# Scores split around wg, gathers before scatters, earlier loads of u, and 47 routed tiles

### What does this kernel compute?

```python
x = x + _layernorm(_L0_attn_ref(_layernorm(x), wq, wk, wv, wg, wo))
x = x + _layernorm(_L0_ffn_ref(_layernorm(x), ...))
...
# _L0_attn_ref
q, k = _rope(q), _rope(k)
retention = jnp.einsum('bhsd,bhtd->bhst', q, k) / math.sqrt(Dh)
retention = retention * decay_matrix[None]
out = jnp.einsum('bhst,bhtd->bhsd', retention, v)
return (out * jax.nn.silu(x @ wg.T)) @ wo.T
...
# _L0_ffn_ref
h1 = jnp.einsum('td,edi->tei', xf, We1) + be1
h3 = jnp.einsum('td,edi->tei', xf, We3) + be3
yo = jnp.einsum('tei,eid->ted', jax.nn.silu(h1) * h3, We2) + be2
y = jnp.einsum('te,ted->td', combine, yo)
z = jax.nn.silu(xf @ ws1 + bs1) * (xf @ ws3 + bs3) @ ws2 + bs2
return y + z
```

### What was edited?

- `attend` is split: the first half of the scores of an own tile is computed between the two halves of wg, the second half after the transposes of the next tile's input and before the rest. VectorE takes the first two masks before it adds u, the last two after it, LN3's statistics after that, and m before the state's R_bd.
- GpSimd computes g of a tile before LN3's rstd of the tile before; the first two pieces of the shared weights are issued before g of the last tile.
- In the routed tiles GpSimd issues the weight gather of tile j + 4 before the scatter of tile j.
- 47 routed tiles run instead of 48. (4,096 pairs over 16 experts need at most 47 tiles.)
- u has 14 buffers instead of 8. Tiles 4 to 9 of it are loaded once routed tile 44 is done, so ten are loaded before the scatters are awaited, where it was four.

```diff
+NJ = NRT - 1
...
             sp.wait_ge(s_su3, 32)
             for t in range(4):
                 u_load(t)
+            sp.wait_ge(s_y, 2 * (NRT - LANES + 1))
+            for t in range(4, 10):
+                u_load(t)
             for r in range(4):
-                sp.wait_ge(s_ysc[r], 16 * len(range(r, NRT, 4)))
+                sp.wait_ge(s_ysc[r], 16 * len(range(r, NJ, 4)))
...
-                if 2 <= t and t + 2 < NT:
-                    u_load(t + 2)
+                if 2 <= t and t + 8 < NT:
+                    u_load(t + 8)
...
                     rsqrt(4 + (t - 1) % 2, s_nmr2)
+                if t == NT - 1:
+                    pool.wait_ge(s_oq, 2 * NT)
+                    pool.wait_ge(s_ok, 2 * NT)
+                    shared_piece(0)
+                    shared_piece(1)
+                if t < NT:
+                    pool.wait_ge(s_oge, 2 * t + 2)
+                    if t > 0:
+                        pool.wait_ge(s_m, 2 * t)
+                    pool.tensor_tensor(g_bf.ap().rearrange("p (h d) -> p h d", d=DH),
+                                       g_f.ap().rearrange("p (h d) -> p h d", d=DH),
+                                       dco_sb[:, t, :][:, :, None].broadcast_to([128, H, DH]), ALU.mult).then_inc(s_gbf, 1)
+                if t > 0:
                     pool.wait_ge(s_var3, t)
...
-            for j in range(NRT):
+            for j in range(NJ):
                 k = tile_at(j)
+                if j + 4 < NJ:
+                    pool.wait_ge(s_y, 2 * (j + 1))
+                    pool.wait_ge(s_wg[j % LANES], 16 * (j // LANES + 1))
+                    weights(j + 4)
                 pool.wait_ge(s_ye0, j + 1)
                 pool.wait_ge(s_ye1, j + 1)
...
-                if j + 4 < NRT:
-                    pool.wait_ge(s_y, 2 * (j + 1))
-                    pool.wait_ge(s_wg[j % LANES], 16 * (j // LANES + 1))
-                    weights(j + 4)
...
-                pe.wait_ge(s_tbe, tuse["k", t])
-                if t > 0:
-                    pe.wait_ge(s_ap, 2 * t)
-                scores(0)
+                if part == 0:
+                    pe.wait_ge(s_tbe, tuse["k", t])
+                    if t > 0:
+                        pe.wait_ge(s_ap, 2 * t)
+                    scores(0)
+                    return
+                pe.wait_ge(s_msk, 4 * t + 2)
+                scores(1)
                 pe.wait_ge(s_rbd, 2 * t + 2)
...
                 values(0)
                 values(1)
-                scores(1)
...
                     half("wg", xf, bank_pair(t, 4)[hf], hf).then_inc(s_og, 1)
+                    if hf == 0:
+                        attend(t, 0)
...
-                attend(t)
+                attend(t, 1)
...
+                if t < NT:
+                    mask(0)
+                    mask(1)
                 if t > 0:
                     xt = xtile[:, (NPT + t - 1) % XR, :]
                     dve.wait_ge(s_ap, 2 * t)
                     dve.tensor_add(xt, xt, ap_f[:, :]).then_inc(s_u, 1)
+                if t < NT:
+                    mask(2)
+                    mask(3)
+                if t > 0:
                     dve.wait_ge(s_u, t)
...
                     moments((xt[:, 0:512], xt[:, 512:1024]), 6 + (t - 1) % 2, t, s_bn3, s_var3)
...
```

More of the change, by code:

```diff
@@ L220, in build_nc, with u_at @@
     Yb = nc.alloc_sbuf_tensor_at("Yb", [128, 4, D], F32, offset=at(Xln2_fm))
-    uring = nc.alloc_sbuf_tensor_at("uring", [128, 8, D], F32, offset=at(Xln2_fm))
-    A.off = ffn_base
+    u_buf = [nc.alloc_sbuf_tensor_at("u_a", [128, 4, D], F32, offset=at(Xln2_fm) + 16384),
+             nc.alloc_sbuf_tensor_at("u_b", [128, 6, D], F32, offset=at(wring[0])),
+             nc.alloc_sbuf_tensor_at("u_c", [128, 4, D], F32, offset=at(Xln2_fm))]
+    A.off = at(wring[1])
     ya = A.alloc("ya", [128, YR, D], F32)
     yb = A.alloc("yb", [128, YR, D], F32)
+    assert A.off <= at(Xg)
+    A.off = at(wring[3])
     acc = A.alloc("acc", [128, 2, D], F32)
     obuf = A.alloc("obuf", [128, 3, D], F32)
-    assert A.off <= at(Xg)
+    assert A.off <= at(wring[3]) + 2 * WROW
+    def u_at(t):
+        n = t % 14
+        if n < 4:
+            return u_buf[0][:, n, :]
+        return u_buf[1][:, n - 4, :] if n < 10 else u_buf[2][:, n - 10, :]
     pT = nc.alloc_psum_tensor("pT", [128, 8, 128], BF16)
@@ L309, in build_nc @@
         s_z, s_zr, s_acc, s_yl = sem("z_mm"), sem("z_read"), sem("acc_ready"), tuple(sem(f"ld_y{i}") for i in range(YR))
-        s_ul = tuple(sem(f"ld_u{i}") for i in range(8))
+        s_ul = tuple(sem(f"ld_u{i}") for i in range(14))
         s_bn4, s_var4, s_nmr4, s_ap4 = sem("ln4_bn"), sem("ln4_var"), sem("ln4_nmr"), sem("ln4_applied")
@@ L361, in u_load @@
             def u_load(t):
-                if t >= 8:
-                    sp.wait_ge(s_out, t - 7)
-                sp.dma_start(out=uring[:, (t + 4) % 8, :], in_=xscr_t[:, t, :]).then_inc(s_ul[t % 8], 16)
+                if t >= 14:
+                    sp.wait_ge(s_out, t - 13)
+                sp.dma_start(out=u_at(t), in_=xscr_t[:, t, :]).then_inc(s_ul[t % 14], 16)
             sp.wait_ge(s_su3, 32)
@@ L404, in _, with shared_piece @@
             wx3 = wxbf.rearrange("r (c d) -> r c d", d=D)
+            def shared_piece(c):
+                cs = slice(c * 256, (c + 1) * 256)
+                pool.dma_start(out=ws1[:, :, cs], in_=wshr[:, 0:8, cs]).then_inc(s_ws13[c], 16)
+                pool.dma_start(out=ws3[:, :, cs], in_=wshr[:, 8:16, cs]).then_inc(s_ws13[c], 16)
             def expert_cast(e):
@@ L437, in _ @@
                 if t == NT - 1:
[L438 to L443, removed]
+                    shared_piece(2)
+                    shared_piece(3)
                 if t == NT:
@@ L446, in _ @@
                     pool.dma_start(out=ws2[:, :, :], in_=wshr[:, 16:24, :]).then_inc(s_ws2, 16)
-                if t < NT:
-                    pool.wait_ge(s_oge, 2 * t + 2)
-                    if t > 0:
[L450 to L453, removed]
             off = bass.IndirectOffsetOnAxis
@@ L490, in _ @@
                                         bounds_check=last_y, oob_is_err=False).then_inc(s_ysc[j % 4], 16)
-                if j + 4 < NRT:
-                    pool.wait_ge(s_y, 2 * (j + 1))
-                    pool.wait_ge(s_wg[j % LANES], 16 * (j // LANES + 1))
-                    weights(j + 4)
-                if j + 5 < NRT:
+                if j + 5 < NJ:
                     pool.wait_ge(s_xgT, j + 3)
@@ L572, in wo_half, with attend @@
                 half("wo", xf, bank_pair(t + 1, 2)[hf], hf).then_inc(s_wo, 1)
-            def attend(t):
+            def attend(t, part):
                 sb, ob = bank_pair(t, 5), bank_pair(t, 6)
@@ L760, in _ @@
             tokens_T(0)
-            for j in range(NRT):
+            for j in range(NJ):
                 up(j)
-                if j + 1 < NRT:
+                if j + 1 < NJ:
                     tokens_T(j + 1)
@@ L767, in _ @@
                 h_T(j)
-            down(NRT - 1)
+            down(NJ - 1)
             pe.wait_ge(s_ws2, 16)
@@ L887, in _ @@
                     y_half(j - 1)
-            y_half(NRT - 1)
+            y_half(NJ - 1)
             for t in range(NT + 1):
@@ L1014, in _, with mask @@
                         scaled_v(k, v_tm[:, :], bank_pair(t, 3)[k], vdo_sb[:, t, :]).then_inc(s_ove, 1)
+                if t < NT:
+                    sb, ob = bank_pair(t, 5), bank_pair(t, 6)
+                def mask(g4):
+                    dve.wait_ge(s_sc, 4 * t + g4 + 1)
+                    dve.tensor_tensor(masked[:, g4, :].rearrange("p (h n) -> p h n", n=128),
+                                      sb[g4 % 2].rearrange("p (h n) -> p h n", n=128), cm4, ALU.mult).then_inc(s_msk, 1)
+                if t < NT:
+                    mask(0)
+                    mask(1)
                 if t > 0:
@@ L1024, in _ @@
                     continue
[L1025 to L1039, removed]
                 dve.wait_ge(s_gbf, t + 1)
@@ L1046, in _ @@
                                       ALU.mult).then_inc(s_m, 1)
+                if t + 1 < NT:
+                    dve.wait_ge(s_st, t + 1)
+                    dve.wait_ge(s_o, 4 * t + 1)
+                    for r in range(2):
+                        dve.tensor_tensor(R_bd[r * 64:(r + 1) * 64, :, r * 64:(r + 1) * 64], R0[r * 64:(r + 1) * 64, :, :],
+                                          pR[r * 64:(r + 1) * 64, :].rearrange("p (j d) -> p j d", d=DH), ALU.add).then_inc(s_rbd, 1)
             def shared_h(c):
@@ L1235, in _ @@
                     dve.wait_ge(s_ap4, t)
-                    dve.wait_ge(s_ul[(t - 1) % 8], 16 * ((t - 1) // 8 + 1))
-                    dve.tensor_tensor(obuf[:, (t - 1) % 3, :], obuf[:, (t - 1) % 3, :], uring[:, (t + 3) % 8, :],
+                    dve.wait_ge(s_ul[(t - 1) % 14], 16 * ((t - 1) // 14 + 1))
+                    dve.tensor_tensor(obuf[:, (t - 1) % 3, :], obuf[:, (t - 1) % 3, :], u_at(t - 1),
```

### Where does the old version spend its time?

One profiled execution on the slowest core, in us unless ns is written; L12 is line 12 of the kernel. 1 busy time (PEld: TensorE's weight loads), 2 busy tenths in 40 slices (PEclk: granted clock), 3 DMA queues, 4 the chain that ended last, 5 costly groups with the idle time before them and its releaser, 6 DMA issues.

```text
span 1456.4 us, 23220 instructions; the slowest of 8 cores (1423.9 to 1456.4 us)
## 1 busy us (share of the span) xinstructions
PE 1258.4 (86%) x7907; PEld 631.0 (43%) x7907; DVE 852.1 (59%) x1348; ACT 409.9 (28%) x468; POOL 328.3 (23%) x537
## 2 busy tenths in 40 slices
PE   0669999999998999999999688998978897998873
PEld 0335555555554545454544343444434443444221
DVE  0548888888887887788787636522212212222697
ACT  0212222222222334344434231122222322232122
POOL 0201111111110222212221400103334434342232
PEclk9989999999999999999999888999899989999997
DMA  9988988989764287567755891258577459563896
GB/s 185 205 195 109 154 149 144 160 145 157 144 131 58 67 121 115 114 131 115 120 99 103 120 176 31 91 205 301 174 242 263 145 182 335 168 215 110 276 326 263
DMA packets 56097, 238.28 MB, mean 164 GB/s; under 512 B 13791, under 2 KB 22367, under 8 KB 50736
## 3 DMA queue, kind: packets, MB, share of 16 engines
q0 software_dynamic: 29552, 153.19, 53.3%
q1 hardware_dynamic: 24128, 75.22, 15.6%
q10 hardware_dynamic: 2304, 8.39, 1.4%
HBM read 360.56 MB, written 96.47 MB: 314 GB/s over the span
## 4 chain that ended last, share of the span: by engine, by line
PE 59%; DMA 17%; DVE 10%; issue 5%; SPq 5%; POOL 2%; ACT 1%; DVEq 0%; POOLq 0%; ACTq 0%
PE pS L516 15%; DMA wring<-wxbf,widx 9%; PE pA L516 7%; PE pB L516 7%; PE pS L733 4%; PE pT L511 3%; DMA ws<-wshr 3%; DMA xtile<-x_pre 3%; PE pS L679 3%; PE pO L516 2%; DMA yb<-ysc 2%; PE pKT L516 2%; PE pA L733 2%; PE pB L733 2%; PE pO L754 2%
## 5 line engine op out<-in xcount | busy, mean ns | idle before, releaser
L390 POOL TENSOR_SCALAR ve<-mv 128x1 f32<-128x1 f32 x112 | 36.2, 323 | 727.4 <-DVE mv L920 727.2
L516 PE MATMUL pS<-wvT,xlnfm 128*128 128x512 bf16 x848 | 194.0, 382 | 0.0
L516 PEld LDWEIGHTS pS<-wvT,xlnfm 128*128 128x128 bf16 x848 | 81.4, 99 | 89.3 <-issue 3.0
L516 PE MATMUL pA<-wkT,xlnfm 128*128 128x512 bf16 x424 | 101.7, 383 | 1.4 <-ACT xlnfm L799 1.4
L516 PE MATMUL pB<-wkT,xlnfm 128*128 128x512 bf16 x424 | 100.2, 379 | 0.0
L733 PE MATMUL pS<-wring,XgT 128*128 128x512 bf16 x384 | 97.4, 399 | 0.0
L488 POOL DMA_INDIRECT ysc<-Yb,ydst x48 | 48.3, 1006 | 201.7 <-DVE Yb L1201 190.8
L917 DVE BATCH_NORM_STATS2 bnb<-xtile 128x6 f32<-128x512 f32 x80 | 55.1, 689 | 56.9 <-DMA vdec_sb<-vdec 39.4
L792 ACT ACTIVATE xln_bf<-xtile,nmr,rstd 128x1024 bf16<-128x1024 f32 x64 | 78.8, 1233 | 12.0 <-POOL nmr L395 12.0
L1208 DVE TENSOR_TENSOR htm<-pB,h 128x512 bf16<-128x512 f32 x24 | 16.6, 692 | 109.3 <-PE pB L733 109.3
L459 POOL DMA_INDIRECT wring<-wxbf,widx x48 | 48.7, 1014 | 127.0 <-DVE tokx L1193 75.7
(11 more groups left out here) (328 smaller groups left out, 2429.4 us busy)
## 6 DMA issues: line engine op xcount, KB each, us to landing
wxbf<-wexp POOLq DMA_DIRECT2D x16, 3072.0 KB, 31.2
xtile<-x_pre SPq DMA_DIRECT2D x48, 512.0 KB, 15.0
xtile<-x_own SPq DMA_DIRECT2D x16, 512.0 KB, 4.0
xscr<-xtile SPq DMA_DIRECT2D x16, 512.0 KB, 14.2
uring<-xscr SPq DMA_DIRECT2D x16, 512.0 KB, 22.6
ya<-ysc SPq DMA_DIRECT2D x16, 512.0 KB, 22.0
yb<-ysc SPq DMA_DIRECT2D x16, 512.0 KB, 23.1
out<-obuf ACTq DMA_DIRECT2D x16, 512.0 KB, 8.3
```

Source lines behind the costliest of these rows:

```text
L516: last = pe.matmul(bank, xf[:, ch * 128:(ch + 1) * 128], wT[wname][:, ch, hf * 512:(hf + 1) * 512], start=(ch == 0), stop=(ch == 7))
```

### How long did it take before?

| | us |
|---|---|
| before, median of 3 | 1470.13 (1462.07 to 1511.96) |
| the profiled execution | 1457.93 |
| its span, slowest core (core 5) | 1456.4 |
| TensorE busy, whole span | 1258.4 (86%) |
| 443 to 835 us (own tiles): TensorE busy, VectorE busy | 355.73, 307.29 |
| 985 to 1345 us (routed tiles): TensorE busy, DMA share | 316.68, 0.65 |
| 1345 to 1420 us (final stretch): VectorE busy, DMA share | 57.98, 0.92 |

### What was expected?

Three stretches had three limits: TensorE-VectorE mask handoffs in own tiles, weight-gather waits in routed tiles, transfers in the final stretch. 10 + 15 + 6 (tile left out) + 7 = 38 us, from 1470 to 1432 us, range 1408 to 1456.

### Faster or slower?

The kernel now needs 1.3% less time.

| | before | after |
|---|---|---|
| median, us | 1466.55 (4 runs, 1462.07 to 1511.96) | 1443.85 (4 runs, 1442.2 to 1446.88) |
| profiled execution, us | 1457.93 | 1442.2 |
| span of the slowest core (core 5), us | 1456.4 | 1440.5 |
| median span of cores 0 to 3, of 4 to 7, us | 1445.5, 1453.9 | 1405.6, 1417.3 |

Medians are of all runs; the ratio leaves disturbed runs out. It is 0.9868 with the 95% interval 0.9838 to 0.9898: faster by 1.3%, some 19 us. The cores gained unequally: core 3 went from 1444.3 to 1389.2 us, the slowest one, core 5, only from 1456.4 to 1440.5, and core 0 not at all (1423.9 and 1423.4).

What follows compares the result with a forecast made beforehand.

Steps and rivals of the forecast that it cites:

- the 15 us that were forecast for it: Routed tiles: gathers issued ahead of scatters take 1.8 us off each of 13 waits, 23 us, counted as 15.
- The prediction's path: Routed tiles: the gather needs only the end of the down matmuls, not the scatter; 1.8 us off a wait.
- The rival: Gathers limited by bytes, not start, and VectorE's order holding own tiles at their old pace: about 1458 us; no separate chance.
- the own tiles, "10 us in all": 16 own tiles: TensorE loses mask waits of about 1.7 us a tile; 0.6 kept as VectorE is shared, 10 us.
- The final stretch, "7 us": From about 1348 us to the end: six u transfers fewer at 1.8 us would save 11 us, VectorE caps it at 7.
- The tile left out, 6 us: Routed tiles: one tile fewer saves three groups of eight matmuls at 1.73 us and some transposes, an estimated 6 us.

### Why was the prediction half right?

**What made the kernel faster.** The forecast was 1432 us, 38 us less than before, within 1408 to 1456; measured were 1443.85, some 19 us less. The range held; the likeliest gain was twice the real one, and the chance of 0.60 for more than 2% was put on the wrong side of 1.3%. The main cause of the measured outcome is that GpSimd issues the weight gather ahead of the scatter: with that part alone put back the kernel took 1463.2 us, a ratio to before of 0.9974, for 0.9868 with the whole change. Of 1.3% some 1.1% go with it, about 15 us of 1464. That this is also the 15 us that were forecast for it is in part luck. The forecast took all of it from TensorE's waits for gathers. By the profiled executions these are 11.8 us a core shorter than with the scatter put ahead (26.2 for 38.0), and on core 5, whose waits the forecast counted, 6.9 us shorter than before (34.1 for 41.0). Another 5.2 us come from a term that it did not have: TensorE's own work in this stretch takes 351.4 us for 356.6, at a mean granted clock of 0.98 for 0.96. Behind one gather wait of 2.58 us the clock was 0.51 for 3.4 us, and eight matmuls took 3.27 us for 1.73; so a wait that is shortened may give back more than its own length, though no run tests the clock by itself.

**Why the gathers' start mattered.** The prediction's path was right: a gather needs only the end of the down matmuls of the lane's tile before, it lands 13 to 15 us later on the chains (13.00 us before, 14.29 after), and TensorE waits for it. The hop from the end of the down matmuls to the gather's start fell from 3.0 us (1300.09 to 1303.07) to 0.8 (1288.21 to 1289.03). The rival, that bytes limit the gathers whenever they start, falls with the run that puts the scatter ahead again: the bytes are the same, and from the first gather to the last scatter the cores take 16.4 us more (399.4 for 383.0).

**The step that failed: the own tiles, "10 us in all".** The forecast had TensorE lose its waits for masks, about 1.7 us a tile, and left 0.6 of it, as VectorE's order would take the rest back. The mask waits went as forecast: where a second buffer for x2_bf keeps the store out of the way, they come to 2.4 us in 15 tiles on core 5, for 26.1 before. More than half was taken back by ScalarE, not by VectorE: TensorE now waits 14.3 us, before the scores, for kT, the transposed keys that ScalarE copies. So freed of the store a tile takes 23.3 us for 24.0, and 15 tiles 9.9 us less on the mean of the cores; the size was right, its reason only in part.

What the forecast put at nothing is what moving LN3 behind the masks would do. It makes x2_bf about 5 us later against mT, in the same program of ScalarE, and the x2 store that x2_bf waits for lands only 24 to 31 us after its issue on core 5, 1.4 us behind an expert cast. The slack that had hidden this landing was gone. On core 5 TensorE waited 16.0 us for mT in 15 tiles, which it did not do before, and these tiles became 7.2 us slower (360.5 to 367.7 us). On the other seven cores they became 1.2 to 10.4 us faster, most on the three whose stores all landed within 24.1 us (10.2 to 10.4 us); but the time is that of the slowest core. With the old order put back the kernel took 1439.87 us, no slower than with the new one; with a second buffer for x2_bf 1435.57, with the casts held until the store had landed 1435.85, and in both no core waited for the store. So of the 10 us forecast about 4 reach the time once the store is out of the way, and none as the kernel stands. The 5.64 us that ScalarE stood before x2_bf were in the trace of the kernel before: a hidden wait with 0.71 us left behind it.

How the cast holds the store can be read from the DMA view of core 5 after, from 511 to 530 us (packets, MB, share of 16 engines):

```profile
q0 software_dynamic: 63, 2.06, 100.1%
q1 hardware_dynamic: 31, 0.06, 1.0%
```

The casts on GpSimd's queue (q0) go in packets of 33 KB, and 63 of them fill the 16 engines for 19 us: 16 x 19 / 63, or 4.8 us each. SyncE's queue (q1) gets 31 packets of 2 KB through meanwhile. Up to 523 us 32 of the cast's packets start and none of SyncE's; why is not shown. From then on they go round by round. From 523.5 to 527.5 us (a packet's whole time counts where it starts, so a share can pass 100%):

```profile
q0 software_dynamic: 16, 0.52, 117.0%
q1 hardware_dynamic: 16, 0.03, 2.4%
```

The next three rounds, up to 540 us, have 16 and 16 again: one packet of each queue for each of the 16 engines, though the one takes 4.8 us and the other 0.1. The Trainium skill's page "DMA: Bandwidth & Descriptors", section "Queues, rings and completion order", says that each DMA engine takes its queues in turn, a whole packet at a time. The trace agrees: four rounds of 16 packets from either queue. A store of 256 KB in 2 KB packets is 128, or 8 for each engine, and 8 turns behind packets of 4.8 us would take 38 us by this estimate, longer than the cast itself, which landed in 31. So the store is over only when the cast is: it landed at 543.5 us, the cast at 543.3.

**The final stretch, "7 us".** The forecast read 25.86 us of a yb load on the chain as a stall, and took the stretch to be paced by its 60 transfers at 1.8 us each, so that six fewer would save time. The chain shows a transfer's whole length from its issue, and buffers for six tiles let it be issued long ahead: VectorE waited 1.6 us for yb after the first load, and the way from its first to its last sum of yb was 86.4 us before and 86.6 after. There was no stall to take away. Loading six tiles of u under the last routed tiles made the last scatter land later, on core 5 after 5.51 us for 2.14 with these loads back in the final stretch. With them back there the kernel took 1440.54 us, the same.

**The tile left out, 6 us.** In its stretch the size was about right (with 48 tiles again the cores take 4.6 us more on average), but the whole kernel took 1440.5 us with 48 tiles, which can't be told from 47.

**What the next wait would be.** Where the own tiles do get faster, TensorE waits 10 to 21 us for the shared weights (with the casts held, over the cores), which need the place of wq and wk. With two buffers for x2_bf 9.9 us are gained in the own tiles on average, and behind this wait 6.1 are left. That this wait would go with another place for these weights wasn't tried.

### What carries over to other kernels?

Before an engine's order is changed, look at the waits that are hidden now, above all for stores from a single buffer: subtract from their slack what the new order makes later. On a chain of waits a transfer's length is no stall; read how long the consumer stood. And where a consumer waits for transfers that start when a buffer comes free, what lies between the freeing and the issue is paid for again and again: here 2.2 us less of it, before 43 gathers, took 11.8 us of waits from TensorE, and 5.2 us of its own work went with them.

### What was not expected?

The same store of 256 KB landed after anything from 2.1 to 31.2 us on core 5 after, by what it met. And cores that run the same program part widely: of the 51 us between core 3 and core 5 after (1389.2 and 1440.5 us) 17.8 arose in the own tiles, where on the one the store landed within the slack and on the other it did not, and 19.8 in the routed tiles (371.0 and 390.8 us from first gather to last scatter), where TensorE waited 18.2 us for gathers on the one and 34.1 on the other, at a granted clock of 1.00 and 0.98; why the gathers came sooner on core 3 is open. Which cores are spared changed from run to run: in the changed kernel ScalarE's waits for the store were least on cores 3, 6 and 1 (0, 8.5 and 12.5 us in all), with u loaded late, where the own tiles are the same, on cores 1, 7 and 2 (5.7, 9.4 and 11.2 us).
